# A transformer layer on eight cores: a new order of the projections, and feed-forward weights stored with their columns outside

### Which function is being tuned?

```python
xn = _layernorm(x)
# attention
q, k, v = heads(xn @ Wq.T + bq), heads(xn @ Wk.T + bk), heads(xn @ Wv.T + bv)
q = q * cos + rotate_half(q) * sin
k = k * cos + rotate_half(k) * sin
attn = softmax(einsum('bhqd,bhkd->bhqk', q, k) * D ** -0.5)
att = einsum('bhqk,bhkd->bhqd', attn, v) -> (B, S, E) @ Wo.T + bo
# feed-forward; mx_quant: blocks of 32 along the contraction share an exponent, 8 bits
h = mx_layernorm(bf16_round(xn), ln_w, ln_b)
h = bf16_round(mx_quant(h) @ mx_quant(W1).T + b1)
h = mx_gelu(h)
h = bf16_round(mx_quant(h) @ mx_quant(W2).T + b2)
return x + att + bf16_round(bf16_round(xn) + h)
```

### Which lines change?

Units 0, 1 and 2 are now three value units that share blocks 0 to 3; K and Q of the first half follow, then K of the second half, then all V of the second half. The late halves of x are spread over units 6 to 9 and the staggered periods after them, and the last two units of the first half interleave their blocks. The store of transposed x and the loads of the rotary tables come later and in parts. The quantized weights are stored with the output column outside and the contraction index inside, so that the last quantization step no longer permutes with a 32-byte stride, while TensorE reads its stationary tile with a stride of 16 or 32 elements. The stores go out per chunk instead of per pair of chunks.

```diff
-UNITS = ([("V", 0, 0), ("V", 1, 0), ("K", 0, 0), ("Q", 0, 0), ("V", 2, 0), ("K", 1, 0), ("Q", 1, 0),
-          ("K", 2, 0), ("Q", 2, 0), ("K", 3, 0), ("Q", 3, 0), ("V", 3, 0)]
-         + [("V", 0, 1), ("K", 0, 1), ("K", 1, 1), ("V", 1, 1), ("K", 2, 1), ("K", 3, 1), ("V", 2, 1), ("V", 3, 1)])
-PERIODS = [(u, b) for b in range(4) for u in (0, 1)]
-for _u in range(2, len(UNITS)):
-    PERIODS += [(_u, b) for b in (range(4) if UNITS[_u][2] == 0 else range(4, 8))]
+UNITS = ([("V", g, 0) for g in range(4)]
+         + [(kind, g, 0) for g in range(4) for kind in ("K", "Q")]
+         + [("K", g, 1) for g in range(4)] + [("V", g, 1) for g in range(4)])
+PERIODS = [(u, b) for b in range(4) for u in (0, 1, 2)]
+PERIODS += [(u, b) for u in range(3, 10) for b in range(4)]
+STAGGER = len(PERIODS)
+PERIODS += [(10, 0), (10, 1), (11, 0), (10, 2), (11, 1), (10, 3), (11, 2), (11, 3)]
+PERIODS += [(u, b) for u in range(12, 20) for b in range(4, 8)]
...
-            if (1 <= p and u <= 1 and nxt < 32) or (u == 4 and nxt < 48) or ((u == 11 and b >= 1) or u == 12) and nxt < 64:
-                for _ in range(2 if p == 1 and s < 2 else 1):
-                    yield ("T",) + halves[nxt]
-                    nxt += 1
+            e = 4 * p + s
+            if e < 36:
+                now = 4 <= e < 12 or e >= 12 and e % 3 != 2
+            elif 6 <= u <= 9:
+                now = s == 1
+            else:
+                now = p >= STAGGER + 3 and s % 2 == 1
+            if now and nxt < 64:
+                yield ("T",) + halves[nxt]
+                nxt += 1
...
+_evs = [n for n, (what, i, *_) in enumerate(ORDER) if what == "E" and i >= 37]
+for _k in range(4 * NPA):
+    PAFTER[_evs[2 * _k]] = _k
...
-QCOST = 3.35
+QCOST = 3.2
...
-            slack += 3.5 - (0.0 if UNITS[PERIODS[i // 4][0]][0] == "V" else 1.8)
+            slack += 3.5 - (0.0 if UNITS[PERIODS[i // 4][0]][0] == "V" else 1.7)
...
-            slack -= 3.2
+            slack -= 3.3
...
+        if n in PAFTER:
+            slack -= 5.5
-        if slack >= QCOST:
+        if slack >= QCOST and what == "E" and i < NE - 8 and (UNITS[PERIODS[i // 4][0]][0] == "V" or i % 2 == 1):
...
-        return (1, 1, 1 + gq % 2)
+        return (1, 1, 2)
...
# TensorE's stationary tiles, and the last quantization step
-    w2t = [at("w2t_a", [128, 32, 128], BF16, 152), ...
+    w2t = [at("w2t_a", [128, 128, 32], BF16, 152), ...
-    w1t = [at(f"w1t_{i}", [128, KT, 128], BF16, (144, 148, 168, 172, 176, 180)[i]) for i in range(6)]
+    w1t = [at(f"w1t_{i}", [128, 128, KT], BF16, (144, 148, 168, 172, 176, 180)[i]) for i in range(NW1)]
-                            mm = t.matmul(bk(RING[(NCI + n) % 8]), w1t[f % 6][:, kt, :], xlt[tb % 2][:, kt, :],
+                            mm = t.matmul(bk(RING[(NCI + n) % 8]), w1t[f % NW1][:, :, kt], xlt[tb % 2][:, kt, :],
-                            mm = t.matmul(bk(RING[(NCI + n) % 8]), w2t[m % 4][:, k, :], gsl[GSLOT[(tb, a)]][:, k, :],
+                            mm = t.matmul(bk(RING[(NCI + n) % 8]), w2t[m % 4][:, :, k], gsl[GSLOT[(tb, a)]][:, k, :],
-                        mm = t.matmul(bk(7), w1b[w % 3][:, kt, :], xl0[:, kt, :], start=(kt == 0), stop=(kt == KT - 1))
+                        mm = t.matmul(bk(7), w1b[w % 3][:, :, kt], xl0[:, kt, :], start=(kt == 0), stop=(kt == KT - 1))
...
-                    if k == 0 and c >= 2:
-                        v.wait_ge(sem("q_st"), 32 * (c // 2))
-                    v.tensor_tensor(qout[:, :, k * 64:(k + 1) * 64], x8.rearrange("p (o j) -> p j o", j=32),
-                                    bcast_mid(qsc[:], 32, 64), ALU.mult).then_inc(sem("v_q"), 1)
+                    if c >= 2:
+                        v.wait_ge(sem(f"q_st{k}"), 32 * (c // 2))
+                    if c < 64:
+                        out = qout[:, k, :].rearrange("p (a o y) -> p o a y", a=2, y=16)
+                        v.tensor_tensor(out, x8.rearrange("p (o a y) -> p o a y", a=2, y=16),
+                                        bcast_in2(qsc[:], 64, 2, 16), ALU.mult).then_inc(sem("v_q"), 1)
+                    else:
+                        v.tensor_tensor(qout[:, k, :].rearrange("p (o j) -> p o j", j=32),
+                                        x8.rearrange("p (o j) -> p o j", j=32),
+                                        bcast_in(qsc[:], 64, 32), ALU.mult).then_inc(sem("v_q"), 1)
...
# the rope tables, the store of transposed x, the guard
-            g.dma_start(cosb[:], cosT[:, 0:T]).then_inc(sem("c_cos"), 16)
-            g.dma_start(ssb[:], ssT[:, 0:T]).then_inc(sem("c_ss"), 16)
+                if e == 4 * ULAST[2] + 3:
+                    for b in range(4):
+                        load_tables(b)
+                if PERIODS[e // 4][0] == LASTQ and e % 4 == 3:
+                    load_tables(PERIODS[e // 4][1] + 4)
...
-                    if i % 4 == 3 and hf[0] == 1 and b < 4:
+                    if e % 4 == 3 and PERIODS[p][0] == 4:
...
-                if what == "E" and i == 4 * ULAST[18] + 3:
+                if what == "E" and i == 4 * ULAST[17] + 3:
                     guard()
```

More of the change, by code:

```diff
@@ L81 @@
 ORDER = list(pe_order())
+NPA = 4
+PAFTER = {}
+_evs = [n for n, (what, i, *_) in enumerate(ORDER) if what == "E" and i >= 37]
+for _k in range(4 * NPA):
+    PAFTER[_evs[2 * _k]] = _k
 QAFTER = {}
-QCOST = 3.35
+QCOST = 3.2
 def _spread():
@@ L96, in _spread @@
         elif what == "T":
-            slack -= 3.2
+            slack -= 3.3
         elif what == "N":
-            slack -= 0.6
-        if slack >= QCOST:
+            slack -= 0.7
+        if n in PAFTER:
+            slack -= 5.5
+        if slack >= QCOST and what == "E" and i < NE - 8 and (UNITS[PERIODS[i // 4][0]][0] == "V" or i % 2 == 1):
             QAFTER[n] = done
@@ L178 @@
 F2_SEQ = [x for part in F2_PARTS for x in part]
+NW1 = 6
 RING = [0, 7, 1, 2, 3, 6, 4, 5]
@@ L225, in build @@
     xlq_h = dtmp("xlq_h", [T, E], BF16)
-    w1q = dtmp("w1q", [64, 128, KT * 128], BF16)
-    w2q = dtmp("w2q", [KT, 128, 64 * 128], BF16)
+    w1q = dtmp("w1q", [64, 128, 128 * KT], BF16)
+    w2q = dtmp("w2q", [KT, 128, 2 * 128 * 32], BF16)
     acc_h = dtmp("acc_h", [KT, 128, T], F32)
@@ L274, in build @@
            at("w_c", [128, KT, 512], BF16, 128)]
-    qout = at("qout", [128, 32, 128], BF16, 128)
+    qout = at("qout", [128, 2, 2048], BF16, 128)
     qin = at("qin", [128, 2, 2048], F32, 136)
@@ L304, in build @@
     h1s = at("h1s", [128, 2, 512], BF16, 118.125)
-    w1b = [at("w1b_a", [128, KT, 128], BF16, 196.25), at("w1b_b", [128, KT, 128], BF16, 200.25),
-           at("w1b_c", [128, KT, 128], BF16, 120.25)]
+    w1b = [at("w1b_a", [128, 128, KT], BF16, 196.25), at("w1b_b", [128, 128, KT], BF16, 200.25),
+           at("w1b_c", [128, 128, KT], BF16, 120.25)]
     hf32 = at("hf32", [128, E], F32, 172.25)
@@ L318, in build @@
     xlt = [at("xlt_a", [128, KT, 512], BF16, 48), at("xlt_b", [128, KT, 512], BF16, 32)]
-    w2t = [at("w2t_a", [128, 32, 128], BF16, 152), at("w2t_b", [128, 32, 128], BF16, 128),
-           at("w2t_c", [128, 32, 128], BF16, 136), at("w2t_d", [128, 32, 128], BF16, 160)]
-    w1t = [at(f"w1t_{i}", [128, KT, 128], BF16, (144, 148, 168, 172, 176, 180)[i]) for i in range(6)]
+    w2t = [at("w2t_a", [128, 128, 32], BF16, 152), at("w2t_b", [128, 128, 32], BF16, 128),
+           at("w2t_c", [128, 128, 32], BF16, 136), at("w2t_d", [128, 128, 32], BF16, 160)]
+    w1t = [at(f"w1t_{i}", [128, 128, KT], BF16, (144, 148, 168, 172, 176, 180)[i]) for i in range(NW1)]
     g1 = at("g1", [128, 2, 2, 512], BF16, 184)
@@ L381, in bcast_in, with bcast_in2, wait_quantized @@
         return bass.AP(a2d.tensor, a2d.offset, [a2d.ap[0], [1, n], [0, m]])
-    def q_stored(pair):
-        return 32 * (pair + 1)
+    def bcast_in2(a2d, n, m, l):
+        return bass.AP(a2d.tensor, a2d.offset, [a2d.ap[0], [1, n], [0, m], [0, l]])
+    def wait_quantized(eng, pair):
+        for k in range(2):
+            eng.wait_ge(sem(f"q_st{k}"), 32 * (pair + 1))
     def chunk_src(c):
@@ L419, in _, with load_tables @@
                 g.dma_start(dst[:], src).then_inc(sem(name), 16)
-            g.wait_ge(sem("s_xn"), 6)
+            g.wait_ge(sem("s_xn"), 4)
             load_unit(2)
-            g.dma_start(cosb[:], cosT[:, 0:T]).then_inc(sem("c_cos"), 16)
-            g.dma_start(ssb[:], ssT[:, 0:T]).then_inc(sem("c_ss"), 16)
+            def load_tables(b):
+                k = b % 4
+                g.dma_start(cosb[:, k * 512:(k + 1) * 512], cosT[:, b * 512:(b + 1) * 512]).then_inc(sem(f"c_cos{k}"), 16)
+                g.dma_start(ssb[:, k * 512:(k + 1) * 512], ssT[:, b * 512:(b + 1) * 512]).then_inc(sem(f"c_ss{k}"), 16)
             def rope_sum(e, nr):
@@ L438, in _ @@
                 prev = max(w for w in range(u) if USLOT[w] == USLOT[u])
-                after.setdefault(4 * ULAST[prev] + 3, []).append(u)
+                late = 6 if UNITS[prev][0] == "K" and UNITS[u][0] == "V" and UNITS[u - 1][0] == "V" else 0
```

(43 more changed lines are left out.)

2 lines of the change are left out of this document (added).

### What does the profiler show before the change?

One profiled execution on the slowest core, in us unless ns is written; L12 is line 12 of the kernel. 1 busy time (PEld: TensorE's weight loads), 2 busy tenths in 40 slices (PEclk: granted clock), 3 DMA queues, 4 the chain that ended last, 5 costly groups with the idle time before them and its releaser, 6 DMA issues.

```text
span 4418.7 us, 70522 instructions; the slowest of 8 cores (4395.3 to 4418.7 us)
## 1 busy us (share of the span) xinstructions
PE 4149.4 (94%) x25728; PEld 2129.5 (48%) x25728; DVE 2575.5 (58%) x2924; ACT 1825.3 (41%) x1964; POOL 519.1 (12%) x630
## 2 busy tenths in 40 slices
PE   4799999899987899999999999999999999999999
PEld 1334444343433566666666664444444444444444
DVE  4766778667876788888887834611155511551141
ACT  2414211321114899999999975100333003300300
POOL 1022344113220000000000000011000110011011
PEclk8899999999998999999999999999999999999999
DMA  8755555566667554545547637398445964476465
GB/s 206 242 135 158 140 129 135 151 162 157 158 167 196 176 193 174 197 171 184 190 156 221 206 107 212 107 248 221 153 153 166 234 211 153 158 223 210 158 191 178
DMA packets 246573, 782.86 MB, mean 177 GB/s; under 512 B 56992, under 2 KB 114176, under 8 KB 200672
## 3 DMA queue, kind: packets, MB, share of 16 engines
q1 hardware_dynamic: 149440, 591.45, 42.0%
q0 software_dynamic: 36320, 119.51, 13.3%
q10 hardware_dynamic: 60480, 67.38, 5.1%
HBM read 646.16 MB, written 176.16 MB: 186 GB/s over the span
## 4 chain that ended last, share of the span: by engine, by line
PE 71%; DMA 9%; DVE 9%; issue 5%; POOL 3%; ACT 2%; SPq 1%; DVEq 0%; ACTq 0%; POOLq 0%
PE psum L916 19%; PE psum L900 15%; PE psum L817 9%; PE psum L796 9%; PE psum L772 6%; PE psum L873 5%; PE psum L847 5%; PE psum L769 3%; DMA qin<-w1h 3%; DMA xn_h<-xnb 3%; POOL stage L433 3%; DMA q_t<-stage 2%; ACT pt L1038 2%; DVE qout L1182 1%; DVE qam L1166 1%
## 5 line engine op out<-in xcount | busy, mean ns | idle before, releaser
L1038 ACT ACTIVATE pt<-psum,cneg 128x1024 bf16<-128x1024 f32 x1024 | 1106.5, 1118 | 118.1 <-PE psum L817 114.4
L1366 DVE TENSOR_REDUCE pam<-g 128x128 bf16<-128x4096 bf16 x32 | 229.1, 7160 | 554.5 <-ACT g L1098 476.7
L1182 DVE TENSOR_TENSOR qout<-qin,qsc 128x2048 bf16<-128x2048 int8 x128 | 505.1, 3946 | 64.2 <-DMA w1q<-qout 48.1
L900 PE MATMUL psum<-xlt_b,w1t 128*128 128x512 bf16 x2048 | 442.5, 379 | 0.0
L1106 ACT ACTIVATE h<-psum,b_s 128x512 bf16<-128x512 f32 x64 | 44.1, 689 | 847.6 <-PE psum L916 847.6
L796 PE MATMUL psum<-vh_a,pt 128*128 128x129 bf16 x4096 | 323.8, 220 | 40.2 <-DVE an L1318 40.2
L796 PEld LDWEIGHTS psum<-vh_a,pt 128*128 128x128 bf16 x4096 | 278.0, 98 | 163.1 <-issue 43.2
L772 PE MATMUL psum<-xnt,w_a 128*128 128x512 bf16 x1536 | 338.7, 380 | 8.8 <-DVE rt L1208 8.5
L433 POOL TENSOR_TENSOR stage<-rt 128x512 bf16<-128x512 f32 x192 | 288.7, 1524 | 460.5 <-DVE rt L1208 447.0
L796 PEld LDWEIGHTS psum<-vh_b,pt 128*128 128x128 bf16 x4096 | 276.8, 98 | 126.2 <-issue 5.6
L1391 DVE TENSOR_TENSOR fo<-xft,h 128x512 bf16<-128x512 bf16 x64 | 27.2, 424 | 512.9 <-ACT h L1106 509.6
(11 more groups left out here) (152 smaller groups left out, 5360.9 us busy)
## 6 DMA issues: line engine op xcount, KB each, us to landing
w1t<-w1q SPq DMA_DIRECT2D x192, 512.0 KB, 3.9
qin<-w1h SPq DMA_DIRECT2D x64, 1024.0 KB, 9.8
qin<-w2h SPq DMA_DIRECT2D x64, 1024.0 KB, 7.0
w1q<-qout SPq DMA_DIRECT2D x64, 512.0 KB
w2q<-qout SPq DMA_DIRECT2D x32, 1024.0 KB
w2t_a<-w2q SPq DMA_DIRECT2D x32, 1024.0 KB, 8.0
w2t_b<-w2q SPq DMA_DIRECT2D x32, 1024.0 KB, 7.1
w2t_c<-w2q SPq DMA_DIRECT2D x32, 1024.0 KB, 8.0
```

Source lines behind the costliest of these rows:

```text
L900: mm = t.matmul(bk(RING[(NCI + n) % 8]), w1t[f % 6][:, kt, :], xlt[tb % 2][:, kt, :], start=(kt == 0), stop=(kt == KT - 1))
L1038: sc.activation(pt[:, gp % NPT, :], psum[:, 2 * (gp % 2):2 * (gp % 2) + 2, :].rearrange("p a b -> p (a b)"), AF.Exp, bias=cneg[:, h:h + 1] ...
L1182: v.tensor_tensor(qout[:, :, k * 64:(k + 1) * 64], x8.rearrange("p (o j) -> p j o", j=32), bcast_mid(qsc[:], 32, 64), ALU.mult).then_inc(s ...
L1366: mark(v.tensor_reduce(pam[:], x.rearrange("p j t -> p t j"), AX.X, ALU.max, apply_absolute_value=True))
```

### How long did it take before?

| What | Before |
| --- | --- |
| Time, three runs | 4420.99, 4427.81 (median), 4936.56 us |
| The profiled execution's own time | 4420.29 us |
| Span in the profile, slowest core | 4418.7 us |
| Granted TensorE clock, mean of that core | 0.981 |
| Busy: TensorE / VectorE / ScalarE / GpSimd | 4149.4 / 2575.5 / 1825.3 / 519.1 us |
| TensorE's weight loads, busy | 2129.5 us |

### What was predicted before the run?

The prediction took TensorE to set the projections' pace wherever x is there, and ScalarE to fill attention. 4428 - 45 - 35 - 5 = 4343 us, with 7 us for strided loads 4350 us; 8 times in 10 within 4285 to 4490 us.

### Faster or slower?

The kernel now needs 2.9% less time.

The changed kernel took 4295.7 us (4295.05 to 4296.0 in three runs), against 4420.99 and 4427.81 us before: a ratio of 0.9709, with a 95% interval of 0.968 to 0.9737, so 128 us or 2.9% less.

The account below looks back on a forecast made before the run.

Parts of the forecast that it names:

- The start: First 200 us of the projections: three value units per block and later x store and rope tables win 45 of 96 us idle.
- The rest of the projections and the first head: From 800 to 1480 us: spread tiles, value units last and an earlier guard give back 35 of TensorE's 88 us idle.
- The cheaper last step: VectorE's last quantization step: 1.5 us less for 128 chunks, 197 us, nearly all off the path, so 5 us gained.
- Weight loads with a stride: TensorE's feed-forward weight loads, 98 ns before: even doubled, they hide behind matmuls that follow each other every 216 ns.
- the 7 us set aside for it: Attention, where loads follow short matmuls: perhaps 50 ns once a step, some 20 us after ScalarE's slack; 7 us counted.
- The risk of the strided load: Feed-forward stage: at 245 ns a load, 7168 matmuls gain 29 ns each, 208 us, ending at 4550 us.

### Why was the prediction right in its direction and range, and what it had wrong?

The predicted time was 4350 us, with 4285 to 4490 us as its range; the measured one was 4295.7 us, 11 us above the range's lower end. The forecast gave its best chance, 0.39, to a time within 2% of the kernel before, and 0.37 to the gain of over 2% that came. The sum of 78 us of gain was 50 us too small.

**What caused the outcome.** The main cause is that TensorE stands idle for less time in the projections: 76.5 instead of 170.3 us until the first score product of attention. That is 93.8 of the 108.8 us by which attention begins earlier, out of 124.8 us for the whole kernel; the other 15.0 us are the same matmuls at a higher granted clock (0.95 instead of 0.91 until the last of the first 48 groups of 16 matmuls, 1.00 instead of 0.98 from there on). What held TensorE up was VectorE's work and stores that ScalarE had to wait for. The new order alone, with the old layout of the weights, took 0.9795 of the time before, about 90 us of the 128 us; the new layout alone, with the old order, took 0.989, about 48 us; the two overlap by some 10 us. In the projections they remove partly the same waits: attention began at 1368.0 us before, at 1262.6 us with the order alone, at 1326.8 us with the layout alone and at 1259.2 us with both. In attention the layout pays for what the order shifts there: from the first score product to the output projection it took 1261.4 us before, 1268.9 us with the order alone, 1243.0 us with the layout alone and 1244.6 us with both.

**The start, 45 us from the third value unit and the relieved DMA queues: the size was right, the reason largely not.** The first 48 groups, those of the first three units, ended 46.6 us earlier. That the sizes agree is in good part luck. In the changed kernel, going back to two units cost only 17 us, and putting the store of transposed x and the rotary tables back cost 9 us there and nothing by the start of attention (1259.4 against 1259.2 us). A part that the prediction didn't name costs as much as the third unit: with the preparation of four tiles for the feed-forward part, and its loads, put back among the first periods, the 48 groups ended 20.6 us later and attention began 22.2 us later. In that trace the store of a normalized tile went out at 240.20 us, behind the store of a prepared tile that VectorE had just finished, and ScalarE had waited 26.13 us when it landed. The three parts put back together made 36 of the 46.6 us; the last 11 us stay open.

**The rest of the projections and the first head, 35 us of gain: too small.** The projections after the start gave 62.2 us and the first head of attention 19.2 us. The forecast took 35 us of the waits of 800 to 1480 us and left out 309 to 800 us, where TensorE waited another 18.6 us before (the longest 8.2, 3.9 and 1.6 us). It priced idle time alone and put nothing on the clock, which gave 16.7 us back up to the end of the first head. The parts measured by undoing one of them in the changed kernel: bunching the late tiles of x delayed attention by 21.3 us, mixing value units among the others by 13.8 us, the old layout by 3.4 us, which is less than the cores differ by. They add up to 38.5 of 62.2 us; that the rest is lost because they hide each other is likely but not shown. Stores of the K and Q periods are a part of it: from the 48th group to attention ScalarE waited 95.7 us for them before and not at all after, and the longest single wait of TensorE there, 20.7 us, ended 2 us after such a wait of 24.6 us. On the kernel before, spreading the late tiles alone won some 30 us.

**The cheaper last step, counted as 5 us because it lies off the path: this step failed.** The size of the saving was right (3946 to between 2286 and 2499 ns, 199 us of VectorE where 197 were forecast), its place was not. The mistake was to judge VectorE by steady attention, where ScalarE does set the pace (792 of 840 us busy), and by the few waits that named it. In the projections the rows named ScalarE's copies and evictions, but with the layout, its cheaper step and its stores per chunk alone changed these waits fell by about half, from 28.9 to 16.3 us and from 20.3 to 10.1 us. And in the new order attention has to quantize 89 of the 128 chunks instead of 78; with the old step VectorE was busy for 1036.6 of 1152.5 us there and TensorE waited 17.0 us in 24 waits for its normalized tiles, against 0.6 us in the changed kernel. The changed layout therefore paid 24 us in attention (1268.9 against 1244.6 us), where 5 us were counted for the whole. 11.4 of these 24 us lie in the first head, where VectorE, with the old layout, waited 34.3 us for the store of its own last pair of chunks, and TensorE 25.9 us for VectorE. Whether it is the shorter step or the store of each chunk by itself that removed this was not tested.

**Weight loads with a stride: right.** The forecast was that a load up to twice as long hides behind a matmul. It grew from 98 to 144 ns, the 1200 us from 2800 us on stayed without idle time (5561 matmuls against 5562), and the stage from the output projection to the end kept its length (1789.3 and 1790.1 us). The Trainium skill's page "SBUF — State Buffer", section "Door 1: The DMA port swizzle", says that each access which crosses into a new 16-byte line pays a penalty. By that rule the trace agrees: every element of these tiles lies 32 or 64 bytes from the last, and the load takes 46 ns more for 128 columns at either stride. In attention the matmuls woven between the others rose from 378 to 387 ns in the median, and the steady part took 1137.3 us before and 1139.6 us after (from the second head's first score product to the last of all), so of the 7 us set aside for it some 2 were used.

**The risk of the strided load, at 245 ns a load and 4550 us for the kernel,** did not occur; at 144 ns, 72 ns are left under the 216 ns of a matmul.

### What carries over to other kernels?

A row that says TensorE waited for ScalarE does not clear VectorE: follow the wait back through the buffers and the in-order transfer queue. A store that waits for VectorE also holds the stores behind it, and a store that stands behind a run of loads holds the engine that needs its buffer (34.3 us here). When work is shifted from one stage to another, price it in the stage that receives it; here the order alone won 105 us of projections and lengthened attention by 7.5 us, until the shifted work was made cheaper and stored chunk by chunk. Optional work (preparation, quantization) and bursts of tiles belong where the engine that does them has room, and spread.

### What did the runs show of the hardware that was not expected?

- A stationary tile read with a stride of 32 or 64 bytes loads in 144 ns instead of 98 ns, the same for both strides, and this stays hidden behind matmuls of 512 columns at 216 ns each.
- VectorE's last quantization step, an int8 read and bf16 write of 128x2048, took 3946 ns with the 32-byte stride on its read, 2499 ns with runs of 16 elements and 2286 ns with both sides in order; the way the scale is repeated changed with it. VectorE's wait for the incoming weights rose from 29.5 to 101.9 us, while the 59.8 us that it waited for the stores of its output went away.
- Moving 8 MB of stores and the rotary tables out of the first 200 us changed the time of the 48th group by 9 us and the start of attention by 0.2 us.
